# Router threshold searched on the raw scores between descent steps, slots turned at the head of the last tile

## The chip, the cores and the metric

The kernel runs on the 8 cores of one Trainium2 chip. Each core computes a part of one batch element: core c takes batch element c // 2, both cores of a pair do the first layer for all 1024 tokens of it, and each then does its own half of the second layer. All cores run the same program. The metric is the device time in microseconds (us) of the slowest core, as the median over several executions. TensorE is called PE here, VectorE DVE, ScalarE ACT, GpSimd POOL and SyncE SP. PE has two clock levels, 1.2 and 2.4 GHz; a "granted clock" of 1.00 in the profile is the higher and 0.50 the lower one.

## The reference, cut to what matters

Layer 0 is causal attention and then a feed-forward part that is itself an attention: a light one in windows of 128 tokens over all tokens, and a heavy one over tokens that a router picks. Layer 1 is a token mixing and two local attention blocks with MLPs. The change touches the light attention and the router.

```python
def coor_descent(s, k):
    logk = jnp.log(jnp.asarray(k, s.dtype))
    def body(_, ab):
        a, b = ab
        a = EPS * (logk - jax.nn.logsumexp((s + b) / EPS, axis=-1, keepdims=True))
        b = -jax.nn.relu(s + a)
        return (a, b)
    a, b = jax.lax.fori_loop(0, N_ITERS, body, (jnp.zeros_like(s[..., :1]), -s))
    return jnp.exp((s + a + b) / EPS)

def route(x, routing_token, num_tokens):
    s = jnp.einsum('bnd,d->bn', x, routing_token)
    k = min(num_tokens * FETCH_K, x.shape[1])
    scores = coor_descent(s, k)
    sel_scores, sel_idx = jax.lax.top_k(scores, num_tokens)
    sel_scores = sel_scores + jax.lax.stop_gradient(1.0 - sel_scores)
    return (sel_scores, sel_idx)
...
light_out = light_local_attn(x, gamma_light, wq_light, wkv_light, wo_light)
scores_q, idx_q = route(x, q_routing_token, NQ)
scores_kv, idx_kv = route(x, kv_routing_token, NKV)
```

N_ITERS is 50, NQ 256, NKV 512. The final scores are exp(min(s - u, 0)) for one number u per row, so they never fall where the raw score s rises.

## The kernel before, in words

`route_and_light_stage` runs both parts together. The light attention goes over 8 tiles (i = 0 to 7) of 128 tokens with 8 heads of 64. While PE works on tile i's probabilities it also projects tile n = i + 1. Its order in a tile is: project q in two halves, turn the first half of the probabilities, project k in two halves, turn the second half, project v in two passes, values, scores of tile n, output in two halves. DVE adds the output to X (`add`), normalises the probabilities (`normalise`), copies the first turned half and the keys, and takes the maxima of the scores. ACT takes the exponentials and copies q, v, the second turned half and the values.

The router works on two rows (queries and keys) of 1024 scores. Each row lies over 64 partitions with 16 scores each (tile `S`, 128x16). Its work is cut into steps that sit between the pieces of the attention: `at(i, point)` names the step of tile i at one of 9 points, so step number 9 i + point. There are 49 descent steps, one level step, 8 digit steps and 4 end steps, 62 in all. The level is therefore at tile 5, point 4, the digits at tile 5, point 5 to tile 6, point 3, and the ends at tile 6, points 4 to 7. All engines work through written-out queues in order, with semaphores between them; no scheduler is involved.

- A *descent step*: DVE sums min(E, w) into `tot` (L1191), PE multiplies it with a block matrix into column 0 of the PSUM tile `p_r` (L995), and DVE's next sum reads it. Every seventh step is a renewal of the reference point (`reference`, L1226 to L1234): four more DVE operations, two exponentials on ACT and one more DVE operation.
- The *level step* takes a logarithm on ACT, `u` and `t` on DVE (L1197, L1199), and the final scores `sc` = exp(t) on ACT. ACT loads a function table before each of the two. DVE waits for `sc`.
- A *digit step* finds four more bits of the threshold among the scores `sc`, from the top: DVE makes 16 candidates `C` (L1205), compares all 16 scores with each (`cmp`, L1207), counts (`num`, L1209); PE adds the counts over the row's partitions (L998); DVE keeps the candidates with enough scores above (`hit`, L1211) and takes the largest as new threshold (`thr`, L1212). The next digit needs this threshold.
- The *end steps* (`better`, `equal`, `chosen`, `placed`, L1240 to L1262) choose among ties and give each chosen token its slot `cs` and its factor `f`. Three of them have a PE matmul (L1002).

After `placed`, SP stores `cs` and `f` to DRAM and loads them back as two rows (L971 to L975). At the end of the stage, behind the last tile's output, PE turns these in 16 small transposes (L1118) and DVE copies them to `SLOT` and `FAC` (L1331, L1332), which the heavy attention uses.

## Time and profile before

| | us |
|---|---|
| timed runs: median of 3 (lowest to highest) | 896.41 (895.81 to 900.42) |
| profiled execution: its own time | 899.9 |
| profiled execution: span of the slowest core (core 1) | 898.1 |
| spans of the 8 cores | 887.4 to 898.1 |
| PE matmul busy over the span | 741.0 (83%) |
| DVE busy | 445.6 (50%) |
| ACT busy | 390.9 (44%) |
| light attention with router, on core 1 | from 265.9 to 403.7 |

The profile is of one execution. Its times below are us from the start of core 1's span. In the rows by stretch the columns are length, then busy time (records) of PE, PE's weight load, DVE, ACT and POOL. Busy time is no measure of what bounds a stage, since it is a mean over stages with different limits, and PE's matmuls are pipelined, so that their durations overlap: the start of one group to the start of the next is the time that it takes from PE. A row of the timeline that starts PE is a group of records; a four-byte matmul has two records each.

### The profile page before, as it was taken

The numbers are of one execution on the slowest core, as the hardware profiler recorded it, in microseconds if no ns is written. First come the engines' busy times: TensorE is split into PE (matmuls) and PEld (weight loads), VectorE is DVE, ScalarE is ACT, GpSimd is POOL, SyncE is SP. The second block draws the span as 40 slices with busy tenths as digits, with TensorE's granted clock in tenths as the row PEclk, the third lists the DMA queues.
The fourth block names the chain that finished last, engine by engine and source line by source line (L and its number), as shares of the span: only waits on it lengthen the run. The fifth ranks groups of instructions, "written<-read, shape, count | busy, mean of one in ns | idle before, by whom it ended". The sixth has DMA issues, their size and how long they took to land. (4 is left out here: it accounts for less than half of the span.)

```text
span 898.1 us, 12065 instructions; the slowest of 8 cores (887.4 to 898.1 us)
## 1 busy us (share of the span) xinstructions
PE 741.0 (83%) x4160; PEld 453.5 (50%) x4160; DVE 445.6 (50%) x1132; ACT 390.9 (44%) x849; POOL 100.4 (11%) x135
## 2 busy tenths in 40 slices
PE   5956999989758889679977595799986988999587
PEld 2512343433227877665645243466654764666476
DVE  3759777830343545633085554366651324466322
ACT  2410556567432434221232442666653427466441
POOL 1060000020000000000000000533310012242000
PEclk9865899989978999778999888999997998799989
DMA  8470920000400000001000521400000000000000
GB/s 222 162 152 3 196 76 13 8 9 13 139 2 1 2 1 2 0 2 48 0 1 0 175 107 40 160 1 1 2 1 0 1 0 1 1 1 2 0 1 24
DMA packets 25068, 35.24 MB, mean 39 GB/s; under 512 B 5304, under 2 KB 16056, under 8 KB 24880
## 3 DMA queue, kind: packets, MB, share of 16 engines
q1 hardware_dynamic: 25008, 34.47, 13.9%
q8 instruction: 34, 0.56, 0.3%
q14 instruction: 26, 0.21, 0.1%
HBM read 28.18 MB, written 3.70 MB: 35 GB/s over the span
## 5 line engine op out<-in xcount | busy, mean ns | idle before, releaser
L815 ACT ACTIVATE ca_pt<-ca_p_s 128x512 f32<-128x512 f32 (+3 forms) x192 | 79.7, 497 | 77.2 <-PE ca_p_s L689 65.9
L652 PE MATMUL ca_p<-ca_ks,ca_qs 96*128 96x512 bf16 (+3 forms) x152 | 51.0, 361 | 19.0 <-PEq L96 9.0
L833 DVE CUSTOM_DVE_ANT_0 g_Y<-ca_p,g_mqk 128x256 f32<-128x256 f32 (+3 forms) x98 | 45.6, 491 | 20.4 <-PE ca_p L652 12.2
L686 PE MATMUL ca_p_s<-ca_qs,ca_ks 99*128 99x512 bf16 (+3 forms) x192 | 52.1, 341 | 2.3 <-DMA ca_qs<-ca_mt 2.1
L1599 ACT ACTIVATE lo_pr<-lo_p_s,lo_nm 128x256 f32<-128x256 f32 (+1 forms) x80 | 36.0, 463 | 36.2 <-DVE lo_nm L1666 36.2
L652 PEld LDWEIGHTS ca_p<-ca_ks,ca_qs 96*128 96x128 bf16 x152 | 14.3, 100 | 60.2 <-DVE ca_mp L833 22.1
L698 PE MATMUL ca_p_o<-ca_pt,ca_vg 128*32 128x512 f32 (+3 forms) x384 | 42.0, 510 | 0.1
L1666 DVE TENSOR_REDUCE lo_nm<-lo_p_s 128x2 f32<-128x512 f32 (+1 forms) x40 | 24.7, 658 | 32.1 <-PE lo_p_s L1481 32.1
L836 DVE TENSOR_REDUCE ca_mp<-ca_p 128x1 f32<-128x512 f32 x54 | 35.2, 681 | 6.2 <-PE ca_p L652 5.8
L1419 POOL TENSOR_TENSOR lo_ta<-lo_xe,g_tab 128x512 f32<-128x512 f32 x22 | 27.9, 1269 | 73.1 <-ACT lo_xe L1580 71.5
L1423 POOL TENSOR_TENSOR lo_tb<-lo_tb,lo_ta 128x512 f32<-128x512 f32 x22 | 28.8, 1308 | 55.6 <-issue 51.0
L2338 DVE SCALAR_TENSOR_TENSOR ml_hh<-ml_p_a,g_ml_vec,ml_ge 128x320 f32<-128x320 f32 (+1 forms) x24 | 12.4, 518 | 44.4 <-ACT ml_ge L2301 44.4
L1435 PE MATMUL lo_p_q<-lo_gx,g_lo_wq 128*128 128x128 f32 x176 | 26.9, 317 | 8.6 <-POOL lo_gx L1413 8.6
L2301 ACT ACTIVATE ml_ge<-ml_p_g,g_ml_vec 128x320 f32<-128x320 f32 (+1 forms) x24 | 12.1, 503 | 46.5 <-PE ml_p_g L2265 46.5
L1435 PEld LDWEIGHTS lo_p_q<-lo_gx,g_lo_wq 128*128 128x128 f32 x176 | 25.2, 228 | 11.3 <-POOL lo_gx L1413 10.5
L1646 DVE TENSOR_SCALAR lo_n<-lo_p_ss 128x512 f32<-128x512 f32 x22 | 15.1, 688 | 31.6 <-PE lo_p_ss L1458 31.6
L1458 PE MATMUL lo_p_ss<-lo_sq,g_blk 128*128 128x512 f32 x44 | 24.0, 628 | 6.3 <-ACT lo_sq L1575 6.3
L2265 PE MATMUL ml_p_a<-ml_hn,g_ml_w 128*128 128x320 f32 (+1 forms) x96 | 28.7, 423 | 0.6 <-DVE ml_hn L2324 0.6
L686 PEld LDWEIGHTS ca_p_s<-ca_qs,ca_ks 99*128 99x128 bf16 x192 | 19.1, 100 | 19.0 <-ACT ca_pt L815 6.9
L1494 PE MATMUL lo_p_t<-g_ident,lo_pr 128*128 128x128 f32 (+1 forms) x152 | 24.5, 282 | 4.8 <-DVE lo_pt L1682 4.7
L1153 ACT ACTIVATE li_pr<-li_p_s,li_nm 128x128 f32<-128x128 f32 x64 | 22.6, 378 | 12.6 <-DVE li_nm L1273 12.6
L1007 PE MATMUL li_p_q<-li_gx,g_li_wq 128*128 128x128 f32 x128 | 21.4, 322 | 7.7 <-POOL li_gx L985 7.7
(372 smaller groups left out, 1657.9 us busy)
## 6 DMA issues: line engine op xcount, KB each, us to landing
g_ml_w<-in_mlp_w_dram SPq DMA_DIRECT2D x2, 1536.0 KB, 13.7
ca_qs<-part_dram SPq DMA_DIRECT2D x18, 128.0 KB, 5.2
ca_ks<-part_dram SPq DMA_DIRECT2D x18, 128.0 KB, 6.6
g_wmod<-in_wmod_dram SPq DMA_DIRECT2D x1, 1536.0 KB, 13.4
part_dram<-sp_part SPq DMA_DIRECT2D x6, 256.0 KB, 2.6
part_dram<-g_part SPq DMA_DIRECT2D x6, 256.0 KB, 2.5
g_tab<-in_tab_dram SPq DMA_DIRECT2D x1, 1536.0 KB, 12.3
g_ml_w<-in_mlp_w_dram SPq DMA_DIRECT2D x2, 768.0 KB, 14.2
```

The costliest lines, as they stand in the source:

```text
L652: pe.matmul(bank[:, 0:c1 - c0], qs[r][0:R0, j, t * P:(t + 1) * P], ks[r][0:R0, j, c0:c1], start=True, stop=True).then_inc(s_s1, 1)
L686: ins = pe.matmul(p_s[j][:, c0:512], ks[u][0:R0 + 3, j, kt * P:(kt + 1) * P], qs[u][0:R0 + 3, j, n * 512 + c0:(n + 1) * 512], start=True, ...
L698: pe.matmul(p_o[32 * j:32 * j + 32, c0:512], vg[u][:, kt, j, :], pt[:, st % 2, j, c0:512], start=(kt == 0), stop=(kt == 4 * n + 3), tile_p ...
L815: act.activation(pt[:, st % 2, j, c0:512], p_s[j][:, c0:512], ACT.Exp).then_inc(s_ex, 1)
L833: ins = dve.tensor_tensor_reduce(kept[:, n % 2, 0:c1 - c0], bank[:, 0:c1 - c0], mqk[:, 512 - (c1 - c0):512], 1.0, -3.0e38, ALU.add, ALU.ma ...
L836: ins = dve.tensor_reduce(mp[:, t, c, j:j + 1], bank[:, 0:c1 - c0], AX_X, ALU.max)
L1419: pool.tensor_tensor(halves(ta[:, x]), halves(xe[:, x]), t_, ALU.mult).then_inc(s_a, 1)
L1423: pool.tensor_tensor(tb[:, x, :], tb[:, x, :], ta[:, x, :], ALU.add).then_inc(s_ad, 1)
L1435: ins = pe.matmul(p_q[:, m * WIN:(m + 1) * WIN], wq[:, k, m * P:(m + 1) * P], gx[:, k, :], start=(k == 0), stop=(k == DK - 1))
L1599: act.activation(pr[q, r, e, mi, 0:kw], p_s[e][q, mi * KW:mi * KW + kw], ACT.Exp, bias=nm[q, r, e, mi:mi + 1], accum_out=sm[q, r, e, mi:mi ...
L1666: dve.tensor_reduce(nm[0:nq(i), r, e, :], grid(p_s[e], i), AX_X, ALU.max, negate=True).then_inc(s_mx, 1)
L2265: ins = pe.matmul(pp[m % 2][:, :], w1[:, k, x, m * P:(m + 1) * P], hn[:, k, :], start=(k == 0), stop=(k == DK - 1))
```

## The change

It has three parts.

1. **The threshold is searched among the raw scores, not the final ones.** It doesn't need the end of the descent, then, so each digit ("event") runs beside the descent. Since the search goes over bit patterns of positive numbers, a first event counts the scores that are not negative. If enough are, `sg` is 1, otherwise -1, and the search runs over Z = sg S with the count `kth` to match. There are 9 events (the sign and 8 digits). Event 2 i is at tile i, point 5, and event 2 i - 1 at tile i, point 0, so that the last is at tile 4, point 5. PE adds the event's matmul (columns 16 to 31 of `p_r`) ahead of the descent matmul of its point, and at the next point waits until DVE has read it. DVE compares and counts an even event behind point 4, and settles it (`hit`, `thr`) behind point 6. It compares an odd event behind point 7, counts it behind point 8 and settles it behind the next tile's point 1.
2. **The steps shrink to 49 descents, the level and 4 ends**, 54 in all, which end at tile 5, point 8. The level step no longer waits for `sc`; `placed` does. `better` first turns the threshold into the scale of `t`, by two more operations (`sb`, `bt`), and compares with `t`.
3. **The turning of the slots moves** from behind the last tile's output to the head of tile 7 on PE. DVE's two copies move behind the second `normalise` of tile 7.

The diff, cut to its core:

```diff
-        steps += [("digit", n) for n in range(N_DIG)] + [("end", n) for n in range(4)]
+        steps += [("end", n) for n in range(4)]
         PTS = 9
+        N_CNT = N_DIG + 1
...
+        def event(i, point):
+            e = 2 * i if point == 5 else 2 * i - 1 if point == 0 else -1
+            return e if 0 <= e < N_CNT else -1
...
                     if kind == "descend":
                         pe.wait_ge(s_sum, n + 1)
+                        e, read = event(i, point), event(i, point - 1)
+                        if read >= 0:
+                            pe.wait_ge(s_dig, 5 * read + (4 if read else 2))
+                        if e >= 0:
+                            width = 16 if e else 1
+                            pe.wait_ge(s_dig, 5 * e + (3 if e else 1))
+                            pe.matmul(p_r[:, 16:16 + width], blk[:, :], num[:, 0:width], start=True, stop=True).then_inc(s_digp, 1)
                         pe.matmul(p_r[:, 0:1], blk_k[:, :], tot[:, :], start=True, stop=True).then_inc(s_w, 1)
-                    elif kind == "digit":
-                        pe.wait_ge(s_dig, 5 * n + 3)
-                        pe.matmul(p_r[:, 0:16], blk[:, :], num[:, :], start=True, stop=True).then_inc(s_digp, 1)
                     elif kind == "end" and n < 3:
-                        pe.wait_ge(s_end, (1, 4, 8)[n])
+                        pe.wait_ge(s_end, (3, 6, 10)[n])
...
                 for i in range(NW):
                     n, more = i + 1, i + 1 < NW
+                    if not more:
+                        turn_slots()
...
-                        dve.wait_ge(s_levela, 2)
-                    elif kind == "digit":
...
+                def sign_counted():
+                    dve.tensor_scalar(gt[:, :], S[:, :], 0.0, 0.0, ALU.is_ge, ALU.add, accum_out=num[:, 0:1]).then_inc(s_dig, 1)
+
+                def sign_settled():
+                    dve.wait_ge(s_digp, 1)
+                    dve.tensor_scalar(pos[:, :], p_r[:, 16:17], rc[:, 2:3], None, ALU.is_ge).then_inc(s_dig, 1)
+                    dve.wait_ge(s_dig, 2)
+                    dve.tensor_scalar(sg[:, :], pos[:, :], 2.0, -1.0, ALU.mult, ALU.add).then_inc(s_dig, 1)
+                    dve.tensor_scalar(kth[:, :], pos[:, :], rc[:, 1:2], rc[:, 3:4], ALU.mult, ALU.add).then_inc(s_dig, 1)
+                    dve.wait_ge(s_dig, 4)
+                    dve.tensor_scalar(Z[:, :], S[:, :], sg[:, :], None, ALU.mult).then_inc(s_dig, 1)
...
                 def better():
-                    end(dve.tensor_scalar(gt[:, :], sc[:, :], best, 0.0, ALU.is_gt, ALU.add, accum_out=cnt[:, :]))
+                    end(dve.tensor_scalar(sb[:, :], best, sg[:, :], None, ALU.mult))
+                    end(dve.tensor_scalar(bt[:, :], sb[:, :], u[:, :], 0.0, ALU.subtract, ALU.min))
+                    end(dve.tensor_scalar(gt[:, :], t[:, :], bt[:, :], 0.0, ALU.is_gt, ALU.add, accum_out=cnt[:, :]))
...
                     route(at(i, 1))
+                    if i:
+                        settled(2 * i - 1)
                     normalise(i, 1)
+                    if not more:
+                        dve.wait_ge(s_turned, 1)
+                        dve.tensor_copy(g["SLOT"][:, :], p_r[:, 0:NSL]).then_inc(s_low, 1)
+                        dve.tensor_copy(g["FAC"][:, :], p_r[:, NSL:2 * NSL]).then_inc(s_low, 1)
...
-                    for point in (4, 5, 6):
-                        route(at(i, point))
+                    route(at(i, 4))
+                    compared(2 * i)
+                    counted(2 * i)
+                    route(at(i, 5))
+                    route(at(i, 6))
+                    settled(2 * i)
                     if more:
                         maxima(n, 0)
                     route(at(i, 7))
+                    compared(2 * i + 1)
                     if more:
                         maxima(n, 1)
                     route(at(i, 8))
+                    counted(2 * i + 1)
```

`compared`, `counted` and `settled` hold the same five operations as the digit step, on Z in place of `sc` and `kth` in place of the row's number.

DVE in tile 5, from the level on. `li_nm` are the maxima, `li_num` a digit's counts, `li_cnt` the first end step's count. Before:

```order
L1197 TENSOR_SCALAR li_u<-li_L,li_ref 128x1
L1199 TENSOR_SCALAR li_t<-li_S,li_u 128x16
L1205 TENSOR_TENSOR li_C<-li_thr,g_li_cand 128x16
L1207 TENSOR_TENSOR li_cmp<-li_sc,li_C 128x256
L1209 TENSOR_REDUCE li_num<-li_cmp 128x16
L1211 SCALAR_TENSOR_TENSOR li_hit<-li_p_r,g_li_rc,li_C 128x16
L1212 TENSOR_REDUCE li_thr<-li_hit 128x1
```

Now:

```order
L1213 TENSOR_SCALAR li_u<-li_L,li_ref 128x1
L1215 TENSOR_SCALAR li_t<-li_S,li_u 128x16
L1287 TENSOR_SCALAR li_sb<-li_thr,li_sg 128x1
L1288 TENSOR_SCALAR li_bt<-li_sb,li_u 128x1
L1289 TENSOR_SCALAR li_gt,li_cnt<-li_t,li_bt 128x16
L1292 TENSOR_SCALAR li_eq<-li_t,li_bt 128x16
L1294 TENSOR_SCALAR li_need<-li_p_r,g_li_rc 128x1
```

The end steps stand where the first digit stood.

PE in tile 6, from the projection of q to the output; `li_p_q`, `li_p_k` and the first `li_p_v` are projections, `li_p_t` the turned probabilities, `li_p_s` scores. Before:

```order
L1007 MATMUL li_p_q<-li_gx,g_li_wq 128x128 x4
L998 MATMUL li_p_r<-li_num,g_li_blkr 128x16
L1007 MATMUL li_p_q<-li_gx,g_li_wq 128x128 x4
L998 MATMUL li_p_r<-li_num,g_li_blkr 128x16
L1046 MATMUL li_p_t<-g_ident,li_pr 128x128 x4
L1007 MATMUL li_p_k<-li_gx,g_li_wk 128x128 x4
L998 MATMUL li_p_r<-li_num,g_li_blkr 128x16
L1007 MATMUL li_p_k<-li_gx,g_li_wk 128x128 x4
```

Now, with the whole of tile 6 and the head of tile 7:

```order
L1028 MATMUL li_p_q<-li_gx,g_li_wq 128x128 x8
L1067 MATMUL li_p_t<-g_ident,li_pr 128x128 x4
L1028 MATMUL li_p_k<-li_gx,g_li_wk 128x128 x8
L1067 MATMUL li_p_t<-g_ident,li_pr 128x128 x4
L1047 MATMUL li_p_v<-g_li_wv,li_gx 128x512 x2
L1077 MATMUL li_p_o<-li_pt,li_v 64x128 x8
L1058 MATMUL li_p_s<-li_kt,li_qt 128x128 x8
L1088 MATMUL li_p_v<-li_os,g_li_wo 128x128 x8
L1021 MATMUL li_p_r<-g_ident,li_slots 128x2 x8
L1021 MATMUL li_p_r<-g_ident,li_fs 128x2 x8
L1067 MATMUL li_p_t<-g_ident,li_pr 128x128 x8
```

No router matmul is left between the pieces of tile 6, and the two groups of slot transposes stand ahead of tile 7's first work.

DVE from tile 0's point 7 to tile 1's second normalisation, where an odd event goes in. Now:

```order
L1207 TENSOR_SCALAR li_mn,li_tot<-li_E,li_w 128x16
L1237 TENSOR_TENSOR li_C<-li_thr,g_li_cand 128x16
L1240 TENSOR_TENSOR li_cmp<-li_Z,li_C 128x256
L1322 TENSOR_REDUCE li_nm<-li_p_s 128x4
L1207 TENSOR_SCALAR li_mn,li_tot<-li_E,li_p_r 128x16
L1248 TENSOR_REDUCE li_num<-li_cmp 128x16
L1207 TENSOR_SCALAR li_mn,li_tot<-li_E,li_p_r 128x16
L1337 SCALAR_TENSOR_TENSOR g_X<-li_p_v,g_MOD,g_X 128x128 x2
L1327 RECIPROCAL li_sm<-li_sm 128x4
L1329 TENSOR_TENSOR li_pr<-li_pr,li_sm 128x512
L1207 TENSOR_SCALAR li_mn,li_tot<-li_E,li_p_r 128x16
L1257 SCALAR_TENSOR_TENSOR li_hit<-li_p_r,li_kth,li_C 128x16
```

Before:

```order
L1191 TENSOR_SCALAR li_mn,li_tot<-li_E,li_w 128x16
L1273 TENSOR_REDUCE li_nm<-li_p_s 128x4
L1191 TENSOR_SCALAR li_mn,li_tot<-li_E,li_p_r 128x16 x2
L1288 SCALAR_TENSOR_TENSOR g_X<-li_p_v,g_MOD,g_X 128x128 x2
L1278 RECIPROCAL li_sm<-li_sm 128x4
L1280 TENSOR_TENSOR li_pr<-li_pr,li_sm 128x512
L1191 TENSOR_SCALAR li_mn,li_tot<-li_E,li_p_r 128x16
```

C and cmp have come in ahead of the second maxima, num ahead of the next tile's first sum, and hit behind its second.

## Rows read from the trace of the kernel before

**Rows 1.** The cores: span from first to last instruction, mean granted PE clock.

```profile
core 1: 898.1 us, clock 0.904
```

**Rows 2.** Busy time by stretch, tiles 4, 5, 6; clock, DMA share, GB/s last.

```profile
339.14:352.29 13.15, 12.34 (x113) 10.72 (x112) 7.46 (x33) 6.57 (x29) 0.75 (x2) 1.00 0.01 2
352.29:370.98 18.69, 15.06 (x112) 12.77 (x110) 11.18 (x38) 9.12 (x30) 0.75 (x2) 0.84 0.00 1
370.98:391.26 20.28, 16.58 (x107) 13.47 (x107) 13.06 (x45) 3.87 (x14) 0.00 (x0) 0.81 0.00 1
```

**Rows 3.** Waits (total us, times, longest) in tiles 1-4, then 5-7.

```profile
DVE li_mn L1191 <- PE li_p_r L995: 13.6, 15, 2.1
...
PE li_p_r L998 <- DVE li_num L1209: 7.3, 7, 2.1
```

**Rows 4.** Timeline, tile 5 from the level: start, duration, instruction, idle before.

```profile
360.18 0.23 DVE L1199 TENSOR_SCALAR li_t<-li_S,li_u 128x16 f32<-128x16 f32 x1
...
361.53 0.17 DVE L1205 TENSOR_TENSOR li_C<-li_thr,g_li_cand 128x16 int32<-128x16 int32 x1 [1.11 <-ACT li_sc L1137]
...
362.19 0.42 DVE L1209 TENSOR_REDUCE li_num<-li_cmp 128x16 f32<-128x256 f32 x1
...
362.67 0.40 PE L998 MATMUL li_p_r<-li_num,g_li_blkr 128*128 128x16 f32 x2 [2.15 <-DVE li_num L1209]
...
362.99 1.16 PE L1037 MATMUL li_p_s<-li_kt,li_qt 64*128 64x128 f32 x16
363.17 0.23 DVE L1211 SCALAR_TENSOR_TENSOR li_hit<-li_p_r,g_li_rc,li_C 128x16 f32<-128x16 f32 x1 [0.56 <-PE li_p_r L998]
363.44 0.17 DVE L1212 TENSOR_REDUCE li_thr<-li_hit 128x1 f32<-128x16 f32 x1
```

**Rows 5.** Timeline, PE in tile 4.

```profile
340.11 0.28 PE L995 MATMUL li_p_r<-li_tot,g_li_blkk 128*128 128x1 f32 x2
340.26 1.14 PE L1007 MATMUL li_p_q<-li_gx,g_li_wq 128*128 128x128 f32 x8
...
349.81 0.38 PE L995 MATMUL li_p_r<-li_tot,g_li_blkk 128*128 128x1 f32 x2 [0.81 <-DVE li_mn L1191]
```

**Rows 6.** Timeline, tile 3 at points 7 and 8, where 8 is a renewal.

```profile
336.35 0.69 DVE L1273 TENSOR_REDUCE li_nm<-li_p_s 128x4 f32<-128x512 f32 x1
...
337.03 0.22 DVE L1226 TENSOR_SCALAR li_dl<-li_p_r,li_ref 128x1 f32<-128x1 int32 x1
337.29 0.21 DVE L1227 TENSOR_SCALAR li_ref<-li_dl,li_mx 128x1 f32<-128x1 f32 x1
...
338.60 0.23 DVE L1191 TENSOR_SCALAR_CACHE_REDUCE li_mn<-li_E,li_w 128x16 f32<-128x16 f32 x1
...
338.90 0.38 PE L995 MATMUL li_p_r<-li_tot,g_li_blkk 128*128 128x1 f32 x2 [0.90 <-DVE li_mn L1191]
```

**Rows 7.** Timeline, tile 6: the third end step and its matmul.

```profile
388.01 0.30 DVE L1251 TENSOR_SCALAR li_sel<-li_cs,li_p_r,li_need 128x16 f32<-128x16 f32 x1 [1.86 <-PE li_p_r L1002]
...
389.01 0.38 PE L1002 MATMUL li_p_r<-li_cs,g_li_lowr 128*128 128x1 f32 x2
```

**Rows 8.** Timeline, PE at the head of tile 7.

```profile
392.80 0.66 PE L1046 MATMUL li_p_t<-g_ident,li_pr 128*128 128x128 f32 x4 [1.51 <-DVE li_pr L1280]
```

**Rows 9.** Timeline, the end of the stage.

```profile
402.15 0.79 PE L1118 MATMUL li_p_r<-g_ident,li_slots 2*128 2x2 f32 x8
402.26 0.61 DVE L1288 SCALAR_TENSOR_TENSOR g_X<-li_p_v,g_MOD,g_X 128x128 f32<-128x128 f32 x2 [7.98 <-PE li_p_v L1067]
...
403.56 0.17 DVE L1332 COPY g_FAC<-li_p_r 128x16 f32<-128x16 f32 x1
```

**Rows 10.** Timeline, PE: wait and half clock in tile 1; tile 7's output.

```profile
304.78 0.38 PE L995 MATMUL li_p_r<-li_tot,g_li_blkk 128*128 128x1 f32 x2 [1.45 <-DVE li_mn L1191]
...
308.12 2.06 PE L1067 MATMUL li_p_v<-li_os,g_li_wo 128*128 128x128 f32 x8
...
398.44 3.79 PE L1067 MATMUL li_p_v<-li_os,g_li_wo 128*128 128x128 f32 x16 [0.72 <-ACT li_os L1177]
```

More of the change, by code:

```diff
@@ L1105, in _ @@
                     values(i)
[L1106 removed]
+                    route(i, 5)
                     if more:
                         scores(n)
[L1109 removed]
+                    route(i, 6)
                     output(i, 0)
[L1111 removed]
+                    route(i, 7)
                     output(i, 1)
[L1113 to L1120 removed]
+                    route(i, 8)
             @block.scalar
@@ L1199, in route @@
                         link(dve.tensor_scalar(t[:, :], S[:, :], u[:, :], 0.0, ALU.subtract, ALU.min))
-                        dve.wait_ge(s_levela, 2)
-                    elif kind == "digit":
-                        link = Chain(dve, s_dig, n, 5)
-                        now, then = thr[:, n % 2:n % 2 + 1], thr[:, (n + 1) % 2:(n + 1) % 2 + 1]
-                        link(dve.tensor_tensor(C[:, :].bitcast(I32), now.bitcast(I32).to_broadcast([P, 16]), cand[:, n, :],
-                                               ALU.bitwise_or))
-                        link(dve.tensor_tensor(cmp_[:, :, :], sc[:, :].rearrange("p (o c) -> p o c", o=1).to_broadcast([P, 16, CH]),
-                                               C[:, :].rearrange("p (j o) -> p j o", o=1).to_broadcast([P, 16, CH]), ALU.is_ge))
-                        link(dve.tensor_reduce(num[:, :], cmp_[:, :, :], AX_X, ALU.add))
-                        dve.wait_ge(s_digp, n + 1)
-                        link(dve.scalar_tensor_tensor(hit[:, :], p_r[:, 0:16], rc[:, 2:3], C[:, :], ALU.is_ge, ALU.mult))
-                        link(dve.tensor_reduce(then, hit[:, :], AX_X, ALU.max))
@@ new lines, in compared @@
+                def compared(e):
+                    if not 0 < e < N_CNT:
+                        return
+                    n = e - 1
+                    now = thr[:, n % 2:n % 2 + 1]
+                    dve.tensor_tensor(C[:, :].bitcast(I32), now.bitcast(I32).to_broadcast([P, 16]), cand[:, n, :],
+                                      ALU.bitwise_or).then_inc(s_dig, 1)
+                    dve.wait_ge(s_dig, 5 * e + 1)
+                    dve.tensor_tensor(cmp_[:, :, :], Z[:, :].rearrange("p (o c) -> p o c", o=1).to_broadcast([P, 16, CH]),
+                                      C[:, :].rearrange("p (j o) -> p j o", o=1).to_broadcast([P, 16, CH]), ALU.is_ge).then_inc(s_dig, 1)
@@ new lines, in counted, with settled @@
+                def counted(e):
+                    if e == 0:
+                        sign_counted()
+                    elif e < N_CNT:
+                        dve.wait_ge(s_dig, 5 * e + 2)
+                        dve.tensor_reduce(num[:, :], cmp_[:, :, :], AX_X, ALU.add).then_inc(s_dig, 1)
+                def settled(e):
+                    if e == 0:
+                        sign_settled()
+                    elif e < N_CNT:
+                        n = e - 1
+                        then = thr[:, (n + 1) % 2:(n + 1) % 2 + 1]
+                        dve.wait_ge(s_digp, e + 1)
+                        dve.scalar_tensor_tensor(hit[:, :], p_r[:, 16:32], kth[:, :], C[:, :], ALU.is_ge, ALU.mult).then_inc(s_dig, 1)
+                        dve.wait_ge(s_dig, 5 * e + 4)
+                        dve.tensor_reduce(then, hit[:, :], AX_X, ALU.max).then_inc(s_dig, 1)
+                        dve.wait_ge(s_dig, 5 * e + 5)
@@ L2472, in constants @@
         k = min(num * FETCH, T)
-        rc[p, :3] = np.log(T / k), np.log(k), num
+        rc[p] = np.log(T / k), 2 * num - T - 1, num, T - num + 1
     c["rc"] = rc
-    digits = [[j << (28 - 4 * n) if n or j < 4 else 0 for j in range(16)] for n in range(N_DIG)]
+    digits = [[j << (28 - 4 * n) if n or j < 8 else 0 for j in range(16)] for n in range(N_DIG)]
     c["cand"] = np.tile(np.array(digits, np.int32), (P, 1, 1))
```

44 lines of the change are left out of this document (21 added, 23 removed).

## The prediction

> **What bounds the kernel now.** I read the core list first [rows 1]: every core runs the same program, core 1 is the slowest, and nothing in this stage waits for another core. So I follow core 1 and assume that a shift there shifts all eight. Then the busy time by tile [rows 2]: tile 4 of the light attention takes 13.15 us, with TensorE (PE) busy for 12.34 of it at the full clock (1.00, the 2.4 GHz level). PE is the bound there, and the descent rides along. Tiles 5 and 6 do the same attention work but take 18.69 and 20.28 us, at a mean granted clock of 0.84 and 0.81. They hold the eight digit searches, the level and the four end steps, one per point. The waits [rows 3] say how: PE waits for the digit's count 7 times out of 8, 7.3 us in all. A digit is a chain of five VectorE (DVE) operations and a matmul that goes through DVE, PE, DVE [rows 4], and one point's worth of attention work doesn't cover it. The half clock (the 1.2 GHz level) that brings tile 5's mean to 0.84 follows on such a wait, one of 2.15 us [rows 4].
>
> **Tile 6, which becomes pure attention.** Tile 4's 13.15 us hold one wait of 0.81 behind a renewal of the reference, and nine descent matmuls. Such a matmul takes 0.15 of PE's time (340.11 to the next group at 340.26), and about 0.3 behind the renewal and before the scores [rows 4, 5]: 7 x 0.15 + 2 x 0.3 = 1.6. What is left is the attention itself, 13.15 - 0.81 - 1.6 = 10.75 us. Nothing else in tile 6 should be late: DVE's attention work of a tile is 5.1 us (two maxima, keys and a turned copy at 0.69, two normalisations at about 0.86, 0.61 of adding [rows 6, 9]), and its order lets each part finish before PE asks. So tile 6 is 10.8 us in place of 20.28: **-9.5 us**.
>
> **Tile 5, where ends take the place of digits.** Up to `t` at 360.18 nothing changes. Now DVE does not wait for the exponential (it waited 1.11 us, at C) nor run C, cmp and num before the point-5 matmul at 362.67 [rows 4]. It runs sb and bt, two 128x1 operations at a pitch of 0.25 [rows 6], and the accumulating gt, whose matmul follows 0.30 behind its start as it does behind the descent's sum (338.60 and 338.90 [rows 6]). `t` starts at 360.18 and lets the next start 0.27 later, as hit does: 360.45 + 0.25 + 0.25 + 0.30 = 361.25. Scores start 0.32 later as now and end at 362.7; `equal` (three small operations, some 0.75) hides beside them, so the second end matmul doesn't wait. Output 0 runs to 363.9. The third end matmul needs maxima (0.65) and then the four operations of `chosen`, 1.0 us from 388.01 to the matmul at 389.01 [rows 7]: 362.75 + 0.65 + 1.05 = 364.45, a wait of 0.55. Output 1 then ends at 365.7, and tile 6 begins there instead of at 370.98: **-5.3 us**. This holds at the full clock. In tile 3 a wait of 0.90 left it at 1.00, in tile 1 one of 1.45 was followed by half clock [rows 6, 10]; here two waits of 0.7 and 0.55 stand 3 us apart, so I take no fall, and price one below.
>
> **Tile 7 and the tail.** The two stores and two loads that carry slots and factors to DRAM and back are issued after `placed` and read at 402.15 now. They move to the start of tile 6 and keep 10 us of attention before their reader, so they cost nothing; SP's queue holds only these. The turning costs PE 1.3 us at the head of tile 7 (402.15 [rows 9] to 403.4), inside the 1.51 us that PE waits there for pr [rows 8]. DVE's two copies (0.17 each) stand before the turned copy that PE waits for: +0.3. The tail loses turning and copies: it ended at 403.56 + 0.17 = 403.73 and would end with the adding, 402.26 + 0.61 = 402.87 [rows 9], -0.9. Together **-0.6 us**.
>
> **What tiles 0 to 4 pay.** Nine events come in: a count for the sign and eight digits, two a tile. On PE each is one matmul of 16 columns. Such a one takes 0.32 of PE's time behind a wait (362.67 to 362.99 [rows 4]), one of a single column 0.15 where it doesn't wait [rows 5]. The nine stand beside a descent matmul that has waited already, so I take 0.2, nearer the latter: 1.8 us. On DVE a digit is C and cmp 0.66, num 0.48, hit 0.27, max 0.20, from start to start [rows 4], 1.6 us, and a tile gets two. DVE is busy for 7.46 us of tile 4's 13.15 [rows 2], so it rises to some 10.7, still below PE's 12.6. The place decides. For even events C, cmp and num stand behind point 4, where DVE waits up to 2.1 us for PE's point 5 [rows 3]: nothing. The hit stands beside the scores: nothing. For odd events C and cmp (0.65) stand before the second maxima, which delays the point-8 sum: 0.1 us in tiles 1 and 2, where PE has 0.97 of output to do; 0.45 in tile 0, where point 7 is a renewal; and 0.6 in tile 3, where point 8 is one and PE already waits 0.90 [rows 6]. PE's point 1 now waits for the hit too, which comes 0.15 after the sum: 0.15 once, where the sum is late (tile 3's renewal), and 0.2 at tile 4's point 6 for the same reason. The sign's own four operations add 0.1 in tile 0. Together 0.1 + 0.1 + 0.45 + 0.6 + 0.15 + 0.2 + 0.1 = 1.7 us, with the matmuls **+3.5 us**. Bounds: 9 x 0.15 = 1.4 if all else hides, and 9 x (1.6 + 0.3) = 17 if no event hides.
>
> A page bears on the small operations. By rows a 128x1 or 128x16 DVE operation takes 0.17 to 0.23 us [rows 4, 6]. The Trainium skill, "VectorE: DVE Perf Modes", section on the TRN2 errata, puts SBUF to SBUF at 58 cycles plus the elements at 0.96 GHz, which would be 0.06 to 0.08 us. By that the waits above would be some 0.5 us less in all. The trace disagrees and the sum doesn't use it.
>
> **Sum.** -9.5 - 5.3 - 0.6 + 3.5 = -11.9 us in the profiled execution (core 1's span 898.1 [rows 1], time 899.9). The three timed runs have a median of 896.41. The stage is the same in both, so I take the difference off the median: **884.5 us**, -1.3%.
>
> **Rivals.**
> *The clock stays up in tile 7.* Now PE is idle for most of 391.3 to 395.7, and the output then takes 3.79 us at half clock [rows 10], where 16 records take some 2.0 at full (the 8 of rows 5 take 0.97 to the next start); with the values 2.6 us are lost. The turning fills 1.3 us of that hole. If that keeps the clock at 1.00, 2.6 us more go: 881.9. Against it: waits of 0.2, 1.3, 0.7 and 0.7 us remain within 6 us, more than the 1.45 that was followed by half clock in tile 1. The Trainium skill, "TensorE: Matmul & The Clock Gate", section "What's actually happening", says that activity releases the throttle, which is the mechanism that this case leans on.
> *The clock falls elsewhere.* In tile 3 the two renewal waits grow, the second from 0.90 to 1.5 [rows 6], past the 1.45 of tile 1 [rows 10], and in tile 5 some remain. A group of eight records takes 2.06 at half clock against 1.14 [rows 5, 10], 0.9 us more; a stretch of two to five groups gives 2 to 5 us: 886.5 to 889.5.
> *The events don't hide (slower).* Each event adds its whole DVE chain to PE, because PE now waits on it at points 5, 6, 0 and 1. From the bound above, 17 us against 15.4 gained: 898, and with a fall of the clock in each of tiles 1 to 4 beyond 900. It decides from 1.7 us an event. Against it: DVE's wait at point 5 [rows 3], and the 5.7 us that DVE is idle in tile 4 [rows 2].
> *The ends keep their price.* `f` still needs ScalarE's exponential before DVE goes on to the adding and tile 6's first normalisation. It is ready at 361.5, when C starts [rows 4], and wanted at 365.2, so this needs a delay of 3.7 us; and tile 6 could be late by its DVE order. Half of tile 6's gain would be left: 889.
>
> **Chances.** The forecast 0.5 (its own range 882.8 to 886.3). Clock up in tile 7: 0.13 (881 to 882.8). Clock falls elsewhere, or the events' waits are double: 0.25 (886.3 to 890). Tile 6 or the ends keep half their price: 0.08 (889 to 893). Events in full: 0.04 (895 to 905). The range 881 to 890 leaves out under 2 in 10. A measurement of this kernel can tell about 0.5% (4.5 us) from no change. Faster by over 0.5%: 0.93, within 0.04, slower 0.03.
>
> **What would show it.** Tile 6 at 10.8 us with a clock of 1.00 and no descent or digit matmul in it; tile 5 at 13.4; the first end matmul 1.1 us after `t` starts; the eight digit matmuls spread over tiles 1 to 4, two in each, with no PE wait on num; tiles 1 to 4 longer by 0.5 to 1.2 each; the turning before tile 7's first pr. It is wrong if a wait of PE on num or hit of over 0.5 us appears in tiles 1 to 4, if tile 6 takes over 12 us, or if granted clock below 1.00 appears in tiles 2 to 6.

## The result and the profile after

The changed kernel takes **885.36 us**, the median of 4 runs (885.2 to 885.84), against 896.84 us for the kernel before on the same chip (895.81 to 900.42). The ratio is 0.9866, 95% interval [0.9838, 0.9894]. The forecast was 884.5 us with a range of 881 to 890.

Core 1 is the slowest again. The cores' spans are 874.6 to 883.4 us, where they were 887.4 to 898.1.

The busy time of core 1 of the changed kernel by stretch, tiles 1 to 7 of the light attention, each from its first q projection to the next tile's; the last ends with the output of tile 7. Columns as in [rows 2].

```profile
294.17:310.77 16.60, 15.15 (x116) 13.43 (x116) 9.91 (x44) 6.60 (x29) 0.75 (x2) 0.85 0.00 1
310.77:325.64 14.87, 13.97 (x115) 12.18 (x116) 9.84 (x43) 4.22 (x14) 0.75 (x2) 0.94 0.01 1
325.64:342.24 16.60, 13.76 (x117) 11.47 (x116) 10.66 (x49) 5.14 (x21) 0.75 (x2) 1.00 0.01 2
342.24:356.04 13.80, 12.75 (x117) 11.16 (x116) 9.02 (x41) 6.30 (x27) 0.75 (x2) 1.00 0.00 1
356.04:369.38 13.34, 12.24 (x110) 10.44 (x108) 8.62 (x34) 8.44 (x27) 0.75 (x2) 1.00 0.01 1
369.38:379.74 10.36, 10.36 (x95) 8.71 (x93) 4.99 (x12) 4.55 (x17) 0.00 (x0) 1.00 0.03 5
379.74:391.06 11.32, 8.11 (x57) 6.96 (x56) 3.01 (x9) 2.95 (x13) 0.00 (x0) 0.70 0.00 0
```

The fourth to sixth lines are tiles 4 to 6 and answer to [rows 2]; the seventh is tile 7. Tile 4 (13.80 against 13.15) pays for its two events. Tile 5 fell from 18.69 to 13.34, tile 6 from 20.28 to 10.36, and in tile 6 PE is busy for the whole of it. Both are back at a clock of 1.00. Tiles 1 and 2, at 0.85 and 0.94, hold half clock.

Tile 5 behind the level, all engines of the changed kernel, answering to [rows 4]:

```profile
363.93 0.23 DVE L1215 TENSOR_SCALAR li_t<-li_S,li_u 128x16 f32<-128x16 f32 x1
364.20 0.21 DVE L1287 TENSOR_SCALAR li_sb<-li_thr,li_sg 128x1 f32<-128x1 f32 x1
364.45 0.21 DVE L1288 TENSOR_SCALAR li_bt<-li_sb,li_u 128x1 f32<-128x1 f32 x1
364.70 0.23 DVE L1289 TENSOR_SCALAR_CACHE_REDUCE li_gt<-li_t,li_bt 128x16 f32<-128x16 f32 x1
...
364.99 0.38 PE L1014 MATMUL li_p_r<-li_cnt,g_li_blkr 128*128 128x1 f32 x2 [0.72 <-DVE li_gt L1289]
...
366.39 0.38 PE L1014 MATMUL li_p_r<-li_cs,g_li_lowr 128*128 128x1 f32 x2
...
368.16 0.38 PE L1014 MATMUL li_p_r<-li_cs,g_li_lowr 128*128 128x1 f32 x2 [0.38 <-DVE li_cs L1302]
```

From `t` to the first end matmul it is 1.06 us (2.49 to the first digit's, before). The second doesn't wait, the third waits 0.38.

The PE timeline of tile 7, answering to [rows 8 to 10]: what the turning fills and what it leaves.

```profile
379.74 0.65 PE L1021 MATMUL li_p_r<-g_ident,li_slots 2*128 2x2 f32 x8
380.25 0.63 PE L1021 MATMUL li_p_r<-g_ident,li_fs 2*128 2x2 f32 x8
381.31 0.66 PE L1067 MATMUL li_p_t<-g_ident,li_pr 128*128 128x128 f32 x4 [0.43 <-DVE li_pr L1329]
383.34 0.63 PE L1067 MATMUL li_p_t<-g_ident,li_pr 128*128 128x128 f32 x4 [1.37 <-DVE li_pt L1372]
384.65 1.98 PE L1077 MATMUL li_p_o<-li_pt,li_v 128*64 128x128 f32 x16 [0.69 <-ACT li_pt L1187]
387.35 3.78 PE L1088 MATMUL li_p_v<-li_os,g_li_wo 128*128 128x128 f32 x16 [0.72 <-ACT li_os L1193]
```

The wait for pr fell from 1.51 to 0.43. The output still takes 3.78 us at half clock. DVE's two copies stand ahead of the turned copy, and PE's wait for that is 1.37. On core 1 of the kernel before it was 0.97:

```profile
394.43 0.63 PE L1046 MATMUL li_p_t<-g_ident,li_pr 128*128 128x128 f32 x4 [0.97 <-DVE li_pt L1317]
```

What PE waits for in tiles 1 to 4, from the same timeline (tile 1's renewal with the output behind it, then the two renewals of tile 3 and that of tile 4):

```profile
304.31 0.39 PE L1009 MATMUL li_p_r<-li_num,g_li_blkr 128*128 128x16 f32 x2 [1.45 <-DVE li_mn L1207]
...
308.64 2.05 PE L1088 MATMUL li_p_v<-li_os,g_li_wo 128*128 128x128 f32 x8
...
329.40 0.35 PE L1010 MATMUL li_p_r<-li_tot,g_li_blkk 128*128 128x1 f32 x2 [1.28 <-DVE li_hit L1257]
...
341.99 0.38 PE L1010 MATMUL li_p_r<-li_tot,g_li_blkk 128*128 128x1 f32 x2 [1.48 <-DVE li_mn L1207]
...
353.59 0.35 PE L1010 MATMUL li_p_r<-li_tot,g_li_blkk 128*128 128x1 f32 x2 [1.05 <-DVE li_hit L1257]
```

No wait is for a count (`num`). In tile 3 the renewal at point 8 waits 1.48 in place of 0.90 [rows 6], in tile 4 it is 1.05 in place of 0.81 [rows 5]. The 1.28 at tile 3's first renewal is no news: the kernel before waited 1.27 there, and tile 2's renewal waits 0.90 in both kernels. All waits of size are at renewals. The kernel before at tile 3's first one:

```profile
327.24 0.38 PE L995 MATMUL li_p_r<-li_tot,g_li_blkk 128*128 128x1 f32 x2 [1.27 <-DVE li_mn L1191]
```

**How the further runs are read.** The cores repeat each other's intervals to 0.05 us, but in two or three patterns that differ only in where half clock falls. I measure, on every core, from the first scores matmul of one tile to that of the next (interval n leads from tile n - 1's scores to tile n's). Tile n's scores are made late in tile n - 1, so interval 3, for one, holds the end of tile 1 and most of tile 2. The *stage* I measure from the first q projection to the first matmul of the routing exchange. Core spans also hold half clock from other stages, which moves them by several us from run to run. Runs in which one die was held back throughout are left out of every number. The changed kernel has

| cores | interval 1 | 2 | 3 | 4 | 5 | 6 | 7 | behind it | stage |
|---|---|---|---|---|---|---|---|---|---|
| 0, 2, 4 | 14.69 | 15.93 | 14.02 | 14.67 | 14.76 | 13.92 | 11.36 | 16.54 | 124.5 |
| 1, 3, 6, 7 | 16.05 | 15.93 | 17.10 | 14.67 | 14.76 | 13.92 | 11.36 | 16.10 | 128.0 |

and core 5 has 131.1, with half clock also in interval 2 (17.56) and behind tile 3's second renewal (interval 5: 18.02); its interval 3 is 15.51. The first row is called the first pattern below, the second row the second. The kernel before has 136.9 on three cores and 138.6 to 138.9 on five. The stage of core 1 went from 138.85 to 128.03, **-10.8 us**; the rest of its -14.7 lies in stages that the diff does not touch.

### The profile page after: what moved, and what is told of

Read it like the earlier page. It is cut to its first block and busy times, and to the rows that moved or that the text cites. A ratio compares the mean times of both kernels' runs of the same rounds, so it can differ in the third digit from the quotient of the medians.

```text
span 883.4 us, 12092 instructions; the slowest of 8 cores (874.6 to 883.4 us)
## 1 busy us (share of the span) xinstructions
PE 731.3 (83%) x4162; PEld 447.9 (51%) x4162; DVE 445.1 (50%) x1140; ACT 390.9 (44%) x849; POOL 100.5 (11%) x135
## 5 line engine op out<-in xcount | busy, mean ns | idle before, releaser
L2323 PE MATMUL ml_p_g<-ml_hn,g_ml_w 128*128 128x320 f32 (+1 forms) x96 | 27.6, 410 | 0.0
L1733 DVE TENSOR_TENSOR lo_pr<-lo_pr,lo_sm 128x512 f32<-128x512 f32 (+1 forms) x40 | 26.6, 664 | 1.4
## 6 DMA issues: line engine op xcount, KB each, us to landing
ca_qs<-part_dram SPq DMA_DIRECT2D x18, 128.0 KB, 5.0
ca_ks<-part_dram SPq DMA_DIRECT2D x18, 128.0 KB, 6.7
```

The costliest lines, as they stand in the source:

```text
L1733: dve.tensor_tensor(pr[q, r, e, :, 0:kw], pr[q, r, e, :, 0:kw], sm[q, r, e, :].rearrange("p (m o) -> p m o", o=1).to_broadcast([nq(i), MH, ...
L2323: ins = pe.matmul(pp[m % 2][:, :], w1[:, k, x, m * P:(m + 1) * P], hn[:, k, :], start=(k == 0), stop=(k == DK - 1))
```

## The experiments

**1. No events.** The search's nine events are left out, so the slots are not the reference's.

```diff
-            return e if 0 <= e < N_CNT else -1
+            return -1
```

> The changed kernel without its nine events: no sign count, no digits, in tiles 0 to 4 (so the threshold stays 0 and the wrong tokens are chosen; the ends, the stores and the turning still run in full). My theory: the events cost what was worked out, about 3.4 us in tiles 0 to 4 at full clock (0.2 for each matmul, 0.45 at tile 0's renewal, 0.6 at tile 3's, the rest in small waits), so the time falls from 885.4 to 882, and to 880.5 if the half clock of tile 1 returns to the length that it had before the change. Tiles 1 to 4 should take 15.4, 13.5, 15.4 and 13.15 us again. Rival, the events are in PE's way in full: about 17 us less, 868. Rival, the events are free and tiles 1 to 4 grew by the clock alone: 885 where the half clock stays, with tiles 3 and 4 unchanged at 16.6 and 13.8.

879.76 to 886.48 us, ratio 0.9866 [0.9823, 0.9909]: that is no different from the changed kernel's, and the whole shows nothing. The stage does: 122.15 us on the cores of the first pattern and 123.5 on the others, 2.3 and 4.5 below the changed kernel. By interval, at like clock, the events cost 0.22, 0.70, (3 can't be compared), 0.43, 1.32 and 0.22. Without them interval 3 is 15.03 us, with half clock in it; with them it is 14.02 on the first pattern and 17.10 on the second. With an estimate of 0.5 for it, between its neighbours' 0.70 and 0.43, the events cost **3.4 us**, where 3.5 was forecast. Interval 5 alone, with tile 3's renewal and tile 4's head, holds 1.32 of it.

**2. Turning at the tail again.** The changed kernel with this part undone.

```diff
-                    if not more:
-                        turn_slots()
...
+                turn_slots()
```

> The changed kernel with the turning of the slots put back behind the last tile's output, and the two copies behind the last adding. My theory: the tail grows from 0.7 to 1.6 us, tile 7 shrinks by the copies' 0.4 us, so +0.4 to +0.5 us: 885.8. Rival, the turning at the head of tile 7 matters for PE's clock: then tile 7's clock falls earlier here and it gains nothing or loses up to 1 us, 886.5 to 887.

886.07 us, ratio 0.9889 [0.9862, 0.9917]. The stage is 128.5 to 128.7 us on the six cores of the second pattern and 125.7 on the two of the first, 0.6 and 1.3 longer. From the PE timeline of this kernel, core 1 (first pattern) and core 0 (second):

```profile
384.05 1.01 PE L1021 MATMUL li_p_r<-g_ident,li_slots 2*128 2x2 f32 x8
384.93 0.99 PE L1021 MATMUL li_p_r<-g_ident,li_fs 2*128 2x2 f32 x8
...
388.99 0.71 PE L1021 MATMUL li_p_r<-g_ident,li_slots 2*128 2x2 f32 x8
389.57 0.63 PE L1021 MATMUL li_p_r<-g_ident,li_fs 2*128 2x2 f32 x8
```

At the tail the turning takes 1.87 us from its first start to its end on core 1, at half clock, and 1.21 on core 0; at the head it takes 1.14. The difference of 0.66 between the two cores is the one between 0.6 and 1.3. So the move is worth 0.6 us (0.4 to 0.5 was expected), and 1.3 where the tail is at half clock, which is what the rival had.

**3. The turning moved alone**, in the kernel before, whose search ends at tile 6's last point.

> The kernel before with only the turning moved to the head of tile 7 (and the two copies behind the second normalisation). My theory: the slots aren't there yet. The loads are issued at 392.8 in the kernel before, where PE starts tile 7 at 391.3, and need one to two us to land, so PE waits until about 394.6, turns until 395.9 and starts its first transposes some 3 us late; the tail gives 0.9 back: +2 to +2.5 us, 899. Rival, the move pays by itself: 896.3.

897.3 us, ratio 1.002 [1.0005, 1.0035]; the stage is 2.3 to 2.95 us longer. PE on core 0 of this kernel:

```profile
392.17 0.65 PE L1091 MATMUL li_p_r<-g_ident,li_slots 2*128 2x2 f32 x8 [3.04 <-DMA li_fs<-f_dram]
```

PE waits 3.04 us for the slots' way through DRAM, as expected. The move is paid for by the search's earlier end, which puts 10 us of attention ahead of this reader.

**4. The odd compare behind point 8.** If PE's wait for the sum is the price of the odd events, it must fall.

```diff
                     route(at(i, 7))
-                    compared(2 * i + 1)
                     if more:
                         maxima(n, 1)
                     route(at(i, 8))
+                    compared(2 * i + 1)
```

> The changed kernel with the comparison of the odd events moved from ahead of the second maxima to behind point 8 (beside its count). My theory: C and cmp (0.65 us) no longer delay point 8, which saves 0.45 us in tile 0, 0.6 in tile 3 and 0.2 in tiles 1 and 2; in return tile 4's point 0 comes up to 0.1 later: -1.1 us, 884.3. In the profile PE's wait at tile 3's point 8 falls from 1.48 back to 0.9. Rival, the delay only moves to the next tile's point 0, whose sum now stands behind C, cmp and num: 885.4 or more, with a wait of PE on the sum at point 0 of tiles 1 to 4.

885.17 and 888.79 us in two runs. On the cores of the first pattern (0, 2, 5, 6) the stage is 123.9, 0.5 less, half of what was expected. On the other four it is 129.2 to 129.4, 1.3 **more**: interval 4 is 15.90 to 15.96 there in place of 14.67, with half clock behind tile 3's first renewal, where PE waits 1.32 (1.28 before). The wait at tile 3's renewal fell as it should (PE, core 0):

```profile
334.68 0.38 PE L1010 MATMUL li_p_r<-li_tot,g_li_blkk 128*128 128x1 f32 x2 [0.94 <-DVE li_mn L1207]
```

1.48 became 0.94. But now the sum of the next tile's point 0 stands behind C, cmp and num, and that tile's points 0 and 1 come some 0.4 us later on PE, so that interval 5 is only 0.15 shorter. The work moved more than it vanished. Intervals 2 to 4 are 0.10 to 0.15 shorter too, and not the 0.45 that tile 0's renewal was to give.

**5. Work beside tile 7's waits.** `fill` multiplies a constant by the value weights into a free bank; nothing reads it.

```diff
+                    if not more:
+                        pe.wait_ge(s_qe, NW)
+                        fill(p_q, 512, 128)
...
+                        pe.wait_ge(s_ke, NW)
+                        fill(p_k, 256)
...
+                        fill(p_k, 256)
```

> The changed kernel, and in tile 7 TensorE multiplies beside its waits: matmuls of a constant by the value weights into two banks that are free, 512 and 128 columns between the two turnings, 256 before the values, 256 before the output; their results are used by nothing. Theory 'half clock in tile 7 is the idling's price': the chip sees TensorE at work and the granted clock in tile 7 goes from 0.70 to near 1.00, the second turning and the output run at full speed, the last interval of the stage (last scores to the routing exchange) goes from 16.1 to 16.5 us down to about 13.9, so 2.6 us less in the stage and some 883 us in all. Rival 'something else holds the clock down there (what VectorE and ScalarE do, or the neighbours)': clock stays near 0.70 and the fillers, at half speed, cost up to 1 us more: last interval 16.5 to 17.5.

The last interval falls from 16.54 (or 16.10) to **13.48 us** on all eight cores, and the stage to 121.4 or 121.5 on six of them and to 125.4 on two (128.0 before). Tile 7 of core 1, from its turning to the end of its output:

```profile
386.74:395.50 8.76, 7.70 (x65) 5.82 (x64) 3.02 (x9) 2.94 (x12) 0.00 (x0) 1.00 0.00 0
```

The clock is 1.00 where it was 0.70 on core 1 of the changed kernel. The whole was 879.53 to 891.6 us, ratio 0.9821 [0.9728, 0.9914], on a chip on which the kernel before itself ran from 895.7 to 909.05. Experiments 6 to 8 ran there too, so what the work is worth in the whole is read from experiments 11 and 12.

**6. Work beside the renewals' waits**, tiles 0 to 4.

```diff
+                        if n and n % PER_REF == 0:
+                            fill(p_o if point in (2, 3, 4) else p_t, 512)
                         pe.wait_ge(s_sum, n + 1)
```

> The changed kernel, and ahead of TensorE's wait at each renewal of the reference in tiles 0 to 4 stands one matmul of a constant by the value weights, 512 columns, into a bank that is free then; its result is used by nothing. At full clock it takes 0.22 us and at half clock 0.43 and so lies inside waits of 1.0 to 1.5 us. Theory 'the waits at renewals let the clock fall': the half clock in tiles 1 and 2 is gone on all cores, their scores-to-scores intervals go from 16.05 to 14.7 and from 17.1 to 14.0 us on the cores that show it, and the stage is at most 124.5 us on all eight in place of 124.5 to 131. Rival 'the pattern comes from before the stage and isn't set by these waits': the two groups of cores stay, at 124.5 and 128.0. In the rival the fillers cost 0 to 0.5 us.

880.2 to 883.59 us, ratio 0.9772 [0.9699, 0.9845]. Interval 3 is 14.02 on **all eight** cores, intervals 2, 4 and 5 are unchanged, the stage is 124.5 to 124.8. PE in tile 1 of core 3:

```profile
299.06 1.12 PE L1020 MATMUL li_p_t<-g_li_wv,g_li_blkr 128*128 128x512 f32 x2
300.58 0.40 PE L1011 MATMUL li_p_r<-li_num,g_li_blkr 128*128 128x16 f32 x2 [0.40 <-DVE li_mn L1213]
302.45 1.14 PE L1094 MATMUL li_p_v<-li_os,g_li_wo 128*128 128x128 f32 x8
303.57 1.14 PE L1094 MATMUL li_p_v<-li_os,g_li_wo 128*128 128x128 f32 x8
```

The wait of 1.45 is down to 0.40 and the output behind it takes 1.14 in place of 2.05. The filler takes 1.12 us at full clock, five times the 0.22 that I had put for it, and still fits into this wait. So the half clock there hangs on PE's idling at the renewals, as the theory had it. Missed: interval 1 keeps 16.0 us on seven cores. Its half clock lies in tile 0, where the stage begins, and is not touched.

**7. Both fillers and the later odd compare.**

> The changed kernel with the work beside tile 7's waits, the work beside the renewals' waits, and the compare of odd digits behind the descent's sum of point 8 in place of ahead of the second maxima. Nothing is left out. If the clock follows TensorE's work in both places, the stage is 124.0 - 2.6 = 121.4 us on all cores, and the whole some 880 us, below both kernels. If it follows neither, the stage stays at 124 to 129 and the time at 885.

Stage 120.9 us on two cores and 121.6 to 121.8 on six. Runs of 876.19, 876.79, 879.67 and 886.46 us; ratio 0.975 [0.9655, 0.9845].

**8. Work beside the digits' waits in the kernel before.** How much of tiles 5 and 6 was clock?

```diff
+                    if kind == "digit":
+                        fill(p_o if n in (6, 7) else p_t, *((512, 512) if n == 0 else (256,)))
```

> The kernel before, with matmuls of a constant by the value weights ahead of TensorE's waits for the digits' counts in tiles 5 and 6: two of 512 columns for the first digit, one of 256 for each other. Their results are used by nothing. It asks how much of the 15.3 us that the change takes off tiles 5 and 6 was half clock and how much the chains themselves. Theory of the prediction (tile 5 and 6 lose digits' waits and the half clock that follows on them): clock in tiles 5 and 6 goes from 0.84 and 0.81 to near 1.00, the two scores-to-scores intervals of 15.16 and 24.84 us become some 14 and 21, so 4 to 5 us of the 15.3 were clock. Rival 'chains only': the clock is up but VectorE's chains end no earlier, so less than 1 us is gained. Rival 'clock doesn't follow': mean clock unchanged and times the same or 0.5 us longer.

895.01 to 904.74 us, ratio 0.9993 [0.9929, 1.0056]. Tiles 5 and 6 on core 0:

```profile
349.18:367.36 18.18, 16.14 (x121) 12.07 (x120) 11.19 (x38) 8.88 (x29) 0.75 (x2) 1.00 0.00 1
367.36:386.30 18.94, 15.20 (x116) 11.44 (x115) 13.06 (x45) 4.12 (x15) 0.00 (x0) 1.00 0.00 1
```

The clock is 1.00 in both, against 0.84 and 0.81 in [rows 2], and yet they take 37.1 us, where core 1 took 39.0. The interval of the digits fell from 24.84 to 22.92 us and the others of them not at all. I expected 4 to 5 us. About 1.04 comes back behind it, in the last interval: at the tail of this kernel the turnings take 1.01 and 0.99 us (0.78 and 0.63 in the kernel before, core 0), and the second turned probabilities 1.08 (0.63). "Chains only" was nearer: some 1.9 us of the 15.3 that tiles 5 and 6 lost was clock, and most of the other 13 was PE waiting on digits and the digits' own work (the fillers may have cost some tenths of it themselves).

**9. Even events made dearer**, by two more compares, into a spare tile, 0.9 us each time.

```diff
                     route(at(i, 4))
                     compared(2 * i)
+                    if 0 < 2 * i < N_CNT:
+                        again(2)
                     counted(2 * i)
```

> The changed kernel, and each of the four even digits (behind point 4 of its tile) makes its compare three times in place of once, the two further ones into a spare tile that nothing reads: 2 x 0.46 = 0.9 us more of VectorE work at each of four places. Theory of the prediction (VectorE waits up to 2.1 us there for TensorE's point 5, so what stands there is hidden): the scores-to-scores intervals of tiles 1 to 4 stay within 0.2 us of the changed kernel's (15.93, 14.02 to 17.1, 14.67, 14.76), the stage grows by less than 0.6 us in all at like clock. Rival 'each event adds its whole VectorE chain': + 0.9 at each of four places, the stage + 3.7 us.

There is one run of this kernel and one of the next, 901.98 and 903.15 us, and nothing is read from these; only the stage is. On the three cores of the first pattern it is 124.1 us, 0.3 **less** than without; intervals 1 to 4 are equal to 0.02 us and interval 5 is 14.41 in place of 14.76, which stays unexplained. DVE on core 2 around one such event:

```profile
326.53 0.43 DVE L1243 TENSOR_TENSOR li_cmp<-li_Z,li_C 128x256 f32<-128x256 f32 x1
...
326.87 0.88 DVE L1248 TENSOR_TENSOR li_spare<-li_Z,li_C 128x256 f32<-128x256 f32 x2
...
329.69 0.23 DVE L1210 TENSOR_SCALAR_CACHE_REDUCE li_mn<-li_E,li_p_r 128x16 f32<-128x16 f32 x1 [1.33 <-PE li_p_r L1013]
```

DVE still waits 1.33 us for point 5. Further compares at even events are free. On the five cores of the second pattern half clock came into interval 5 behind tile 3's renewal (16.05 in place of 14.76), though the wait there is 1.43 and not longer; why is open.

**10. Odd events made dearer**, by one more compare, 0.46 us each time, ahead of the second maxima.

> The changed kernel, and each of the four odd digits (ahead of the second maxima of its tile) makes its compare twice in place of once, the second into a spare tile that nothing reads: 0.46 us more of VectorE work at each of four places. Theory of the prediction (the price of the odd events lies in TensorE's wait for the sum behind them; full where that point is a renewal, some 0.1 elsewhere): + 0.46 in tile 0's and tile 3's stretch, + 0.1 to 0.45 in each of tiles 1 and 2, since the cover of one output is then nearly used up: + 1.1 to + 1.8 us at like clock. Rival 'hidden as the even ones are': below + 0.4 in all. Rival 'clock falls too': + 2 to + 5 us on the cores where half clock follows.

Intervals 2, 3 and 4 grow by 0.46 each where the clock is alike (15.93 to 16.39, 14.01 to 14.47, 14.67 to 15.13): the full price in every tile, renewal or not. On three cores, those with 14.47, interval 4 is 16.46 to 16.52 with half clock in it. Interval 5 goes from 14.76 to 16.50 or, on the same three cores, to 18.13. PE in tile 3 of core 0, one of those:

```profile
340.45 0.42 PE L1013 MATMUL li_p_r<-li_tot,g_li_blkk 128*128 128x1 f32 x2 [1.89 <-DVE li_mn L1210]
340.72 2.06 PE L1031 MATMUL li_p_q<-li_gx,g_li_wq 128*128 128x128 f32 x8
...
343.29 2.06 PE L1031 MATMUL li_p_q<-li_gx,g_li_wq 128*128 128x128 f32 x8
```

The renewal's wait, 1.48 before, is 1.89, and half clock follows at once. On the other five cores it follows 1.6 us later. The stage is 130.6 us on the three (first pattern, 6.1 more) and 129.3 to 129.5 on the five. The rival "hidden" fell, and "clock falls too" holds beside the price of 0.46 a tile. On the five cores interval 3 got shorter meanwhile (17.10 to 15.47), so that their sum is only 1.4 us up.

**11 and 12. Both fillers, and the changed kernel, on one chip.**

> The changed kernel with the work beside tile 7's waits and beside the renewals' waits, and the odd digits' compare where the changed kernel has it. Nothing is left out. If the two fillers' gains add up and the later compare was worth 0.1 to 0.15 us in each of four intervals with the clock held: stage 121.4 us on the cores without half clock in tile 1 and 122.2 on those with it, in place of 120.9 and 121.7. If the later compare gave nothing once the clock is held: 120.9 and 121.7 here too. Against the changed kernel on the same chip the whole is 3 to 6 us shorter if the stage decides (124.5 or 128.0 less 121.4 or 122.2), and the same if the cores that end last owe their time to other stages.

> The changed kernel itself, beside the one with both fillers on the same chip, so that their difference in time doesn't rest on two chips. Stage 124.5 us on cores without half clock in tile 1 and 128.0 (or 131) on the others; time 3 to 6 us above the kernel with both fillers, if the stage decides; equal to it otherwise.

| kernel | runs, us | ratio to before | stage, us |
|---|---|---|---|
| changed | 885.98, 890.33, 890.78, 891.86, 895.33 | 0.9890 [0.9855, 0.9924] | 124.5 (2 cores), 127.9 to 128.0 (5), 131.1 (1) |
| with both fillers | 879.62, 882.01, 882.52, 882.56 | 0.9788 [0.9768, 0.9808] | 121.4 (4 cores), 122.3 (4) |

The two intervals of the ratio don't meet. The fillers take 8 to 9 us more off. The stage got shorter by 3 us on cores of the first pattern, by 5.6 on those of the second, and on core 5, the slowest in the changed kernel's profile, by 9.6 (131.1 to 121.5). In tile 7 of core 1 with both fillers:

```profile
376.72 1.25 PE L1020 MATMUL li_p_q<-g_li_wv,g_li_blkr 128*128 128x512 f32 x4
378.23 0.63 PE L1073 MATMUL li_p_t<-g_ident,li_pr 128*128 128x128 f32 x4 [0.27 <-DVE li_pt L1386]
...
381.36 2.05 PE L1094 MATMUL li_p_v<-li_os,g_li_wo 128*128 128x128 f32 x16
```

The output of 3.78 us is 2.05. Against experiment 7 the later odd compare is worth 0.55 us with the clock held (121.45 to 120.9), again half of 1.1.

## Why the forecast held, and where it did not

**Tile 6**: forecast 10.8 us, measured 10.36 with PE busy throughout. The mechanism held; what was mis-sized is the nine descent matmuls that were taken off tile 4, put at 1.6 us. They come to 13.15 - 0.81 - 10.36 = 1.98, or 0.22 each.

**Tile 5**: forecast 13.4 and measured 13.34; the first end matmul 1.1 behind `t` and 1.06; its wait 0.7 and 0.72. The third's wait was put at 0.55 and was 0.38. "I take no fall" of the clock held: 1.00.

**Tile 7 and tail**: forecast -0.6, measured 10.89 to 11.32 for the tile and 1.58 to 0.72 for the tail, -0.43. The turning was to lie inside the wait for pr, and does. The copies were put at 0.3 and cost 0.4 (PE's wait for the turned copy rose from 0.97 to 1.37). That the loads cost nothing was right here; by experiment 3 it would not have been without the search's earlier end.

**Events**: +3.5 forecast, 3.4 at like clock by experiment 1. The split by parity is shown by experiments 9 and 10: extra work at even events costs nothing, at odd ones all. The size by place was close (interval 5: 1.15 forecast with its matmuls, 1.32 measured), but experiment 4 shows that the wait at tile 3's renewal is no price by itself: 0.54 less of it gave 0.15. "0.1 us in tiles 1 and 2" holds for the first 0.65 us only: the next 0.46 are paid in full, since PE's output covers no more.

**The clock** is where the forecast was incomplete. On core 1 tiles 0 to 4 grew by 4.9 us, not 3.5: about 1.5 is a longer half clock in tiles 1 and 2, where the interval of 15.06 became 17.10. The rival "the clock falls elsewhere" had put new half clock at tile 3's second renewal, whose wait grew to 1.48 as forecast, and in tile 5. It came at tile 3's on core 5 alone, and in tile 5 not at all (core 1 has 1.00 in both). What came instead, on four cores, is that the half clock behind tile 1's wait, which is 1.45 in both kernels, lasted longer: before it ended with tile 1's outputs, now it takes in tile 2's first projection too (1.99 us at 310.77 on core 1, 1.17 before); why is open. On three cores the half clock of interval 3 went away. The size that I gave it, 2 to 5 us, was for a rival with a chance of 0.25 and not in the sum. Two of my signs of a wrong forecast did appear: a clock of 0.94 in tile 2, and PE's waits on a hit of 1.28 and 1.05. The second was a badly chosen sign. These waits are at renewals, where the kernel before had 1.27 (tile 3) and 0.81 (tile 4, [rows 5]), so the new ones are 0.01 and 0.24 longer; the hit is only the last of several things that PE waits for there. Tiles 1 to 4 were to grow by 0.5 to 1.2 each and grew by 1.21, 1.41, 1.18 and 0.65 on core 1, the first two with the longer half clock.

**The rival "clock stays up in tile 7"** did not come: 0.70. The turning's 1.3 us of work was not enough beside the remaining waits of 0.43, 1.37, 0.69 and 0.72. Experiment 5 shows that the mechanism is real and worth 2.6 us on cores of the second pattern, which core 1 has (16.10 to 13.48, as was worked out), and 3.1 on the others, once the rest of the hole is filled. The Trainium skill, "TensorE: Matmul & The Clock Gate", section "What's actually happening", says that activity releases the throttle, and experiments 5 and 6 agree: matmuls that nobody reads raised the clock from 0.70 to 1.00 and took the 2.05 us output back to 1.14.

**The sum** of tiles 5 to 7 and the tail is -15.7 against -15.4 forecast, tiles 0 to 4 +4.9 against +3.5: -10.8 in the stage against -11.9. The median fell by 11.5 us between the two kernels' runs. The 1.1 that the stage gave too little and what came from other stages (-2.8 us on core 1 behind it, which nothing in the diff accounts for) partly cancel. That the number came within 0.9 us is luck in part: it was nearer than the clock's part deserved.

## What to carry to other kernels

Split the price of work that is interleaved into another engine's shadow by where it stands: here 0.9 us more of VectorE work was free where VectorE would have waited for the matmul, and 0.46 more cost its full length where a matmul waited for VectorE, so add to it in one place to find out which. What a serial chain taken off the path gave was here mostly waiting and only in small part clock (13 and 2 us), and a step moved forward must find its input ready: the same move cost 2.3 us or more without the earlier end of the search and won 0.6 to 1.3 with it. Where half clock follows on TensorE's idling and banks are free, unread matmuls inside the waits are worth a trial: here they gave 2.6 to 3.1 us in one tile, and 8 to 9 us of the whole with those at the renewals, beside the 11.5 us of the change itself.
